# Slot experts: gate and up with stationary weights, the product comes out turned, two tiles ahead; normalisation moved among the gathers

### What does this kernel compute?

```python
def _L1_ffn_ref(x, w_router, w_fc, w_gate, w_proj):      # x is layernorm(h)
    cap = int(LOAD * K * max(1, T / E))                  # 64
    gate_probs = jax.nn.softmax(jnp.einsum('btc,ce->bte', x, w_router), axis=-1)
    top_k_probs, positions, indices, expert_inputs = jax.vmap(lambda xb, pb: _dispatch(xb, pb, cap))(x, gate_probs)
    ...
    gg = jnp.einsum('enc,ech->enh', expert_inputs, w_gate)
    h = jnp.einsum('enc,ech->enh', expert_inputs, w_fc)
    h = jax.nn.silu(gg) * h
    o = jnp.einsum('enh,ehc->enc', h, w_proj)
    ...
    y = jax.vmap(_collect)(expert_outputs, indices, positions, top_k_probs)
```

### What was edited?

Gate and up are formed with the weights stationary and the turned rows moving, in two halves of 128 columns, so that hidden channels lie on partitions; `turn_h` and `copy_h` go away, and VectorE writes `hT` (three buffers) directly. Gate and up run two tiles ahead of down. The normalised rows have four buffers instead of three. POOL does the normalisations of a coming pair among gathers instead of scatters, and the four of the first two pairs ahead of all scatters. The dispatch is spread over 19 steps instead of 15 and starts 2 steps earlier; sums come 6 steps later (`ADD_AT`).

```diff
-    ADD_AT = 4
+    ADD_AT = 10
...
-        return 0 if p == 2 else (p - 3) * E2 + 12
+        return 0 if p == 2 else (p - 3) * E2 + 10
...
-        xs, xr_T = m.sb("xs", [P, 3, PT, D]), m.sb("xr_T", [P, 2, T])
+        xs, xr_T = m.sb("xs", [P, 4, PT, D]), m.sb("xr_T", [P, 2, T])
...
 # POOL
-            norm.power(nc, pool, 0)
-            norm.power(nc, pool, 1)
-            scatter(0, 0, 3)
-            norm.power(nc, pool, 2)
-            scatter(0, 3, 6)
-            norm.power(nc, pool, 3)
-            scatter(0, 6, PT)
-            scatter(1, 0, 4)
+            for b in range(4):
+                norm.power(nc, pool, b)
+            scatter(0, 0, PT)
+            scatter(1, 0, 3)
             norm.power(nc, pool, 4)
-            scatter(1, 4, 6)
+            scatter(1, 3, 5)
             norm.power(nc, pool, 5)
-            scatter(1, 6, PT)
+            scatter(1, 5, PT)
             norm.power(nc, pool, 6)
-            scatter(2, 0, 3)
             norm.power(nc, pool, 7)
-            scatter(2, 3, PT)
-            for j in range(1, PAIRS):
-                gather(j - 1)
-                p = j + 2
-                if p < PAIRS:
-                    scatter(p, 0, 3)
-                    if p + 1 < PAIRS:
-                        norm.power(nc, pool, 2 * p + 2)
-                    scatter(p, 3, 5)
-                    if p + 1 < PAIRS:
-                        norm.power(nc, pool, 2 * p + 3)
-                    scatter(p, 5, PT)
-            gather(PAIRS - 1)
+            scatter(2, 0, PT)
+            for j in range(PAIRS):
+                gather(j, 0, 3)
+                if j + 4 < PAIRS:
+                    norm.power(nc, pool, 2 * j + 8)
+                gather(j, 3, 5)
+                if j + 4 < PAIRS:
+                    norm.power(nc, pool, 2 * j + 9)
+                gather(j, 5, PT)
+                if j + 3 < PAIRS:
+                    scatter(j + 3, 0, PT)
...
 # TensorE
                 if n >= 2:
-                    pe.wait_ge(hs_ready, n - 1)
-                for c in range(2):
-                    mm = nc.tensor.matmul(pG[n % 2][:, 0:2 * I2], xT[:, n % 2, c, :], wgu[:, e, c, :], start=c == 0, stop=c == 1)
+                    pe.wait_ge(hT_ready, n - 1)
+                for w in range(2):
+                    for c in range(2):
+                        mm = nc.tensor.matmul(pG[n % 2][:, w * P:(w + 1) * P], wgu[:, e, c, w * I2:(w + 1) * I2], xT[:, n % 2, c, :],
+                                              start=c == 0, stop=c == 1)
...
             for n in range(N):
+                if n + 3 < N:
+                    turn(n + 3)
                 if n + 2 < N:
-                    turn(n + 2)
-                turn_h(n)
-                if n + 1 < N:
-                    gate_up(n + 1)
+                    gate_up(n + 2)
                 down(n)
...
 # ScalarE: copy_h(n) goes; copy_x(n + 3), silu(n + 2), copy_o(n)
...
 # VectorE
             for p in range(2):
-                for k in range(15):
+                for k in range(5):
+                    ahead(p, k)
+            for p in range(2):
+                for k in range(6, 19):
                     ahead(p, k)
             gated(0)
+            gated(1)
             for n in range(N):
-                for k in range(15):
+                if n + 2 < N:
+                    gated(n + 2)
+                for k in range(19):
                     p = pair_at(n, k)
                     if p is not None:
                         ahead(p, k)
                 t = summed_tile(n)
                 if t is not None:
                     add(t)
-                if n + 1 < N:
-                    gated(n + 1)
```

More of the change, by code:

```diff
@@ L1943, in top2_experts @@
         xt, o, got_rows = m.sb("xt", [P, XT, D]), m.sb("o", [P, 4, D]), m.sb("got_rows", [P, GR, 2, D])
-        xT, gs, hs, hT = m.sb("xT", [P, 2, 2, P]), m.sb("gs", [P, 2, I2]), m.sb("hs", [P, 2, I2]), m.sb("hT", [P, 2, P])
+        xT, gs, hT = m.sb("xT", [P, 2, 2, P]), m.sb("gs", [P, 2, P]), m.sb("hT", [P, 3, P])
         norm = Norm(m)
@@ L1948, in top2_experts @@
         names = ("loaded", "consts_in", "flag_set", "consts_ready", "xn_ready", "r_turned", "r_copied", "lg_full", "lg_read", "step", "exp_done",
-                 "hot_ready", "counted", "count_read", "slots_ready", "scattered", "x_turned", "xT_ready", "gu_full", "silu_ready", "hs_ready",
-                 "h_turned", "hT_ready", "down_full", "o_ready", "summed", "stored")
+                 "hot_ready", "counted", "count_read", "slots_ready", "scattered", "x_turned", "xT_ready", "gu_full", "silu_ready",
+                 "hT_ready", "down_full", "o_ready", "summed", "stored")
         (loaded, consts_in, flag_set, consts_ready, xn_ready, r_turned, r_copied, lg_full, lg_read, step, exp_done,
-         hot_ready, counted, count_read, slots_ready, scattered, x_turned, xT_ready, gu_full, silu_ready, hs_ready,
-         h_turned, hT_ready, down_full, o_ready, summed, stored) = (m.sem(x) for x in names)
+         hot_ready, counted, count_read, slots_ready, scattered, x_turned, xT_ready, gu_full, silu_ready,
+         hT_ready, down_full, o_ready, summed, stored) = (m.sem(x) for x in names)
         o_out, w_in = ([m.sem(f"{x}{k}") for k in range(4)] for x in ("o_out", "w_in"))
@@ L1968, in summed_tile @@
         def summed_tile(n):
-            j, u = n // E2 - 1, n % E2 - ADD_AT
-            return j * PT + u if j >= 0 and 0 <= u < PT else None
+            j, u = divmod(n - E2 - ADD_AT, E2)
+            return j * PT + u if j >= 0 and u < PT else None
+        rest = range(sum(summed_tile(n) is not None for n in range(N)), TILES)
         @block.sync
@@ L2000, in _ @@
                     store(t)
-            for t in range((PAIRS - 1) * PT, TILES):
+            for t in rest:
                 store(t)
@@ L2015, in scatter, with gather @@
                         nc.gpsimd.indirect_dma_start(S["slots_x"][0:(p + 1) * PAIR_ROWS, :], bass.IndirectOffsetOnAxis(ap=write_slot[:, c, t:t + 1], axis=0),
[L2016 to L2021, removed]
+                                                     xs[:, p % 4, u, :], None, bounds_check=(p + 1) * PAIR_ROWS - 1, oob_is_err=False).then_inc(scattered, 16)
+            def gather(p, a, z):
+                if a == 0:
+                    for k in range(4):
+                        pool.wait_ge(o_out[k], 64 * (p + 1))
+                for t in range(p * PT + a, p * PT + z):
                     if t >= GR:
@@ L2071, in turn_row @@
                 for t in range(TPB):
-                    mm = nc.tensor.transpose(pR[:, t * P:(t + 1) * P], xs[:, b // 2 % 3, b % 2 * TPB + t, c * P:(c + 1) * P], ident[:, :])
+                    mm = nc.tensor.transpose(pR[:, t * P:(t + 1) * P], xs[:, b // 2 % 4, b % 2 * TPB + t, c * P:(c + 1) * P], ident[:, :])
                 mm.then_inc(r_turned, 1)
@@ L2103, in gate_up, with down @@
                 if n >= 2:
-                    pe.wait_ge(hs_ready, n - 1)
-                for c in range(2):
-                    mm = nc.tensor.matmul(pG[n % 2][:, 0:2 * I2], xT[:, n % 2, c, :], wgu[:, e, c, :], start=c == 0, stop=c == 1)
+                    pe.wait_ge(hT_ready, n - 1)
[3 more added lines that the diff above has]
+                                              start=c == 0, stop=c == 1)
                 mm.then_inc(gu_full, 1)
-            def turn_h(n):
-                pe.wait_ge(hs_ready, n + 1)
+            def down(n):
+                pe.wait_ge(hT_ready, n + 1)
                 if n >= 2:
                     pe.wait_ge(o_ready, n - 1)
[L2113 to L2117, removed]
+                nc.tensor.matmul(pD[n % 2][:, 0:D], hT[:, n % 3, :], wd[:, n % E2, :], start=True, stop=True).then_inc(down_full, 1)
             pe.wait_ge(loaded, 32)
[L2120 to L2125, removed]
+            for b in range(2):
+                for c in range(2):
+                    turn_row(b, c)
+                logits(b)
+            count(0)
+            for b in range(2, 4):
+                for c in range(2):
+                    turn_row(b, c)
+                logits(b)
+            count(1)
             turn(0)
@@ L2128, in _ @@
             gate_up(0)
+            turn(2)
+            gate_up(1)
             for n in range(N):
+                if n + 3 < N:
+                    turn(n + 3)
                 if n + 2 < N:
-                    turn(n + 2)
-                turn_h(n)
-                if n + 1 < N:
-                    gate_up(n + 1)
+                    gate_up(n + 2)
                 down(n)
-                for k, half, c in ((1, 0, 0), (2, 0, 1), (3, 1, 0), (4, 1, 1)):
+                for k, half, c in ((3, 0, 0), (4, 0, 1), (6, 1, 0), (7, 1, 1)):
                     p = pair_at(n, k)
                     if p is not None:
-                        if half and c == 0:
-                            logits(2 * p)
                         turn_row(2 * p + half, c)
[L2142 to L2145, removed]
+                for k, half in ((5, 0), (8, 1)):
```

(55 more changed lines are left out.)

### What did one profiled run look like?

One profiled execution on the slowest core, in us unless ns is written; L12 is line 12 of the kernel. 1 busy time (PEld: TensorE's weight loads), 2 busy tenths in 40 slices (PEclk: granted clock), 3 DMA queues, 4 the chain that ended last, 5 costly groups with the idle time before them and its releaser, 6 DMA issues. The chain is left out here.

```text
span 3714.9 us, 59218 instructions
## 1 busy us (share of the span) xinstructions
PE 3200.5 (86%) x21384; PEld 1846.5 (50%) x21389; DVE 1887.1 (51%) x3731; ACT 1404.8 (38%) x2194; POOL 1098.2 (30%) x1100
## 2 busy tenths in 40 slices
PE   6858999999979999798999955799999999657875
PEld 6533445444436655455666622444444444245664
DVE  2136777677644543111111166588877776334543
ACT  2224555555522214121222252244444444224453
POOL 0057777777610006100000071000000000046774
PEclk9978999999989999898999987699999998669997
DMA  0000000000004003525331126000000000114555
GB/s 19 27 0 1 1 1 1 1 1 1 1 14 143 1 1 125 187 100 179 113 106 53 41 86 216 1 1 1 1 1 1 1 1 1 71 49 134 174 181 164
DMA packets 139371, 204.68 MB, mean 55 GB/s; under 512 B 21000, under 2 KB 117479, under 8 KB 134490
## 3 DMA queue, kind: packets, MB, share of 16 engines
q1 hardware_dynamic: 87897, 114.36, 9.3%
q0 software_dynamic: 23040, 56.40, 4.8%
q10 hardware_dynamic: 28224, 30.95, 2.5%
HBM read 119.53 MB, written 92.84 MB: 57 GB/s over the span
## 5 line engine op out<-in xcount | busy, mean ns | idle before, releaser
L482 ACT ACTIVATE dif_prob<-dif_score 128x2048 f32<-128x2048 f32 (+1 forms) x192 | 306.3, 1595 | 308.6 <-PE dif_score L554 308.5
L442 POOL TENSOR_TENSOR dif_rr<-dif_ss,dif_rms_half_neg 128x16 f32<-128x16 f32 x128 | 386.4, 3019 | 10.0
L1880 ACT ACTIVATE ma_prob<-ma_score 102x2048 f32<-102x2048 f32 x128 | 240.5, 1879 | 317.6 <-PE ma_score L1592 317.6
L363 DVE RECIPROCAL dif_rden<-dif_den 128x512 f32<-128x512 f32 x64 | 214.7, 3355 | 201.0 <-PE dif_den L568 200.9
L722 DVE TENSOR_TENSOR ro_hs<-ro_gs,ro_pU 128x512 f32<-128x512 f32 x96 | 66.0, 687 | 451.4 <-ACT ro_gs L692 451.4
L1731 DVE TENSOR_REDUCE ma_qtok<-ma_score 128x8 f32<-128x1632 f32 x128 | 237.8, 1858 | 74.4 <-PE ma_score L1583 74.2
L450 POOL TENSOR_SCALAR_AFFINE_SELECT dif_prob<-dif_prob 128x512 f32<-128x512 f32 x256 | 183.2, 730 | 238.3 <-ACT dif_prob L482 238.3
L774 POOL TENSOR_TENSOR ma_var<-ma_mv,ma_eps 128x4 f32<-128x4 f32 x16 | 3.2, 199 | 774.6 <-DVE ma_mv L770 774.6
L568 PE MATMUL dif_o<-dif_prob,dif_v 128*32 128x512 f32 (+3 forms) x2048 | 195.1, 453 | 26.4 <-DVE dif_yh L365 21.8
L648 PE MATMUL ro_pG<-t_rows,ro_xT 128*128 x384 | 186.7, 609 | 27.1 <-DMA t_rows<-in_ro_gu_dram 27.1
L554 PE MATMUL dif_score<-dif_turned 16*128 16x512 f32 (+3 forms) x2048 | 194.2, 471 | 10.4 <-ACT dif_prob L482 8.0
(11 more groups left out here) (300 smaller groups left out, 6292.7 us busy)
## 6 DMA issues: line engine op xcount, KB each, us to landing
t_rows<-in_ro_gu_dram SPq DMA_DIRECT2D x32, 1024.0 KB, 5.2
t_rows<-in_ro_down_dram POOLq DMA_DIRECT2D x32, 512.0 KB, 4.4
scratch_slots_x<-ma_zeros SPq DMA_DIRECT2D x16, 1024.0 KB, 10.8
se_xt<-scratch_slots_x SPq DMA_DIRECT2D x128, 128.0 KB, 2.6
scratch_slots_y<-se_o SPq DMA_DIRECT2D x128, 128.0 KB, 2.3
scratch_sorted_x<-sh_zeros SPq DMA_DIRECT2D x12, 1024.0 KB, 10.7
scratch_sorted_y<-t_rows ACTq DMA_DIRECT2D x96, 128.0 KB, 1.7
t_rows<-scratch_sorted_x ACTq DMA_DIRECT2D x92, 128.0 KB, 2.1
```

The lines of the kernel that those rows point to most:

```text
L363: nc.vector.reciprocal(rden[:, :], den[:, :]).then_inc(rden_ready, 1)
L442: nc.gpsimd.tensor_tensor(rr[:, c], ss[:, c], half_neg[:, :], ALU.pow).then_inc(rms_ready, 1)
L482: nc.scalar.activation(prob[:, s, :, 0:WIDTH[s]], score[:, :, 0:WIDTH[s]], ACT.Exp, scale=HD ** 0.5).then_inc(exp_done, 1)
L1880: nc.scalar.activation(prob[0:HALF_KEEP, kc, :, :], score[0:HALF_KEEP, :, :], ACT.Exp, scale=HD ** -0.5).then_inc(exp_done, 1)
```

### How long did it take before?

| | |
|---|---|
| time, median of 3 (lowest to highest) | 3707.66 us (3698.39 to 3718.06) |
| profiled execution, its span | 3716.47 us, 3714.9 us |
| granted clock, whole span | 0.926 |
| busy in the span: PE, DVE, ACT, POOL | 3200.5, 1887.1, 1404.8, 1098.2 us |
| the changed stage: first tile's gate and up, last | 3306.4 us, 3681.6 us |
| busy in 3500 to 3540 us: PE, DVE, ACT, POOL | 32.25, 18.67, 19.28, 30.55 us |
| granted clock in 3500 to 3540 us | 0.87 |

### What was predicted before the run?

The prediction took POOL, more than TensorE, to bound the last stage. Its terms, 22 (loop) + 15 (start) + 18 (end) = 55 us, taken from 3707.7 us gave 3653 us, 8 in 10 between 3627 and 3688.

### What happened to the run time?

Faster: a run takes 1.2% less time than it did.

The changed kernel takes 3664.97 us (median of 4 runs, 3657.56 to 3674.64) against 3706.64 us before: ratio 0.9879, 95% interval 0.9861 to 0.9898. That is 41.7 us less; 55 had been forecast.

What follows compares the result with a forecast made beforehand.

Steps and rivals of the forecast that it cites:

- POOL sets the pace of the loop: Last stage: POOL, issuing the indirect DMAs, bounds more than TensorE; its work is about 42.8 us per pair of batches.
- TensorE's own step: Gate and up on TensorE: eight passes of 128 columns take about 1.2 us at most, against 1.03 us for four of 256.
- The ring of normalisation, slots and scatters: Loop: POOL waits for slots whose making starts only after its own next scatters; about 5 us a pair lost.
- The loop's 22 us: Loop: POOL runs without a break from first gather to last scatter, saving about 22 us over four to five pairs.
- The start's 15 us: Start: four normalisations precede the scatters, pair 1's slots are ready when POOL is free, pair 2 follows; 15 us saved.
- The end's 18 us: End: shorter tiles running two ahead return about half of POOL's waits for stored results (30.5 us) and sums (4.6 us).
- the way to slower: TensorE, waiting for POOL, falls to the lower clock; a pair lasts about 60 us, total near 3770 us; chance of slower 0.04.

### Why was the prediction right in the whole and wrong in its terms?

**The main cause.** The change saves 41.7 us (3706.64 to 3664.97 us, ratio 0.9879, 0.9861 to 0.9898) because two lists were reordered: VectorE adds a pair's results six tiles later, and POOL normalises coming pairs among its gathers. With the tile part taken back, so that POOL's order (with the fourth buffer and the new plan of the dispatch) and the later sums were left, the kernel took 3669.99 us (0.9885, 0.9859 to 0.9910), and 34.0 of the 41.0 us that the stage gained were still there. With the later sums alone, the kernel before took 3688.34 us (0.9942, 0.9922 to 0.9962), 22.2 us of the stage. The new order of POOL with its plan of the dispatch, by the difference of these two kernels, brings 34.0 - 22.2 = 11.8 us; it was not run with the sums as early as before. The tile part, stationary weights and two tiles ahead, brings the last 7 us of the stage by its rows (the totals with and without it, 3664.97 and 3669.99 us, have overlapping intervals), and 8.0 us when added alone to the kernel before (3701.39 us, 0.9982, 0.9972 to 0.9991).

**POOL sets the pace of the loop: held.** The prediction said that POOL, not TensorE, bounds the stage. A pair went from 47.85 to 44.5 us by the normalisations' rows. In 120 us of the loop POOL's busy time grew from 88.91 to 93.47 us while that of TensorE's matmuls fell from 99.01 to 91.86, and over the whole kernel POOL's stayed the same. In a pair of the changed loop POOL goes from one instruction to the next without a wait over half a microsecond; the gaps of about 0.30 us between its DMAs count as idle, so the busy share understates how long POOL is taken up. The Trainium skill, Perfetto Trace Analysis, section "Identifying the Most-Contended Engine", judges GpSimd by its busy share, but TensorE by the matmul work done against its peak and by the busy share of its weight loads, not by that of its matmuls. The trace agrees as far as it was read so: the weight loads were busy 78.59 us of the 120 before and 82.28 after, below POOL's 88.91 and 93.47. TensorE's own step held too: eight passes of 128 columns were put at 1.2 us at most and took 1.06.

**The ring of normalisation, slots and scatters: held, but the order alone does not bring all of the loop's gain.** The prediction said that about 5 us a pair were lost because POOL waits for slots whose making starts only after its own next scatters. Before, that wait was 4.01 us in each of the late pairs; with the change POOL has no wait of a microsecond left in the loop. The rival, that shorter tiles would shorten the ring by themselves, fell: with the tile part alone a pair still took 47.8 to 48.0 us. From the first gather of pair 0 to that of pair 5 the kernel before took 231.9 us, with the later sums alone 226.6, with the new order added to them 219.9, and with the shorter tiles as well 218.6. So 5.3 of the 13.3 us came from the sums, 6.7 from the order and 1.3 from the tiles.

**The loop's 22 us: mis-sized, 13.3.** The forecast was 47.85 - 42.8, about 5 us a pair, over four to five pairs. Two steps failed. The 47.85 us were read from two late pairs and taken for all, but, from first gather to first gather, the first two pairs before took 44.8 and 46.3 us. And the pair after takes 44.5 us, not POOL's summed 42.8: from one first scatter to the next first gather 21.0 us pass (3482.56 to 3503.60 us), and the gathers with both normalisations take 23.7 us (3458.83 to 3482.56 us), without a wait over half a microsecond, where the prediction had 20.4 and 22.4.

**The start's 15 us: mis-sized, 5.4.** The prediction had the first four normalisations, now ahead of all scatters, bring the slots of pair 1 sooner, and pair 2 follow. The mechanism was there: pair 1's first scatter came 9.4 us sooner (68.1 to 58.7 us into the stage). But the prediction let "pair 2 follow" and passed over what the same diff does to it: its dispatch got 19 steps in place of 15, and POOL stood 17.27 us for its slots. With pair 2 put back on 15 steps that wait was 1.34 us, the first gather came 10.8 us sooner, and the kernel took 3657.61 us (0.9858, 0.9839 to 0.9877). 5.4 + 10.8 = 16.2 us: the forecast gain was there and two thirds of it were given back.

**The end's 18 us: about right (22.3) for a wrong reason.** The prediction gave it to shorter tiles that run two ahead. Those brought 6.8 us of it (82.0 us with the old tile, 75.2 with the new). 16.3 us came from the sums: VectorE stood up to 8.36 us at the sum of an earlier pair, with the gating of the next tile, whose silu was long done, behind it in the list, and TensorE with it; so the last two pairs were stored late, and POOL waited 15.70 and 14.48 us for them. With the later sums alone these waits were 4.51 and 9.54 us; with the whole change but the old tiles the last was 11.45 us, and with the whole change 4.36. The prediction did not mention the changed step of the sums at all, though it was in the diff. What it did name brought, by difference, 41.0 - 22.2 = 18.8 us of its 55, which would have left the kernel near 3688 us, the upper edge of its range; that the time lies well inside is in part luck.

**The sums are also a condition of the order.** With the changed kernel's sums at step 7 in place of 10 the time was 3723.64 us (1.0028, 1.0013 to 1.0042), all gain lost and more: the sums got ahead of the statistics in VectorE's list, and POOL, which needs these statistics in the middle of its gathers, waited 6.41 and 6.69 us in a pair. What the parts bring is therefore not a plain sum in every order: the new order with early sums is worse than the old order.

**The clock: the way to slower did not come.** The granted clock in the loop was 0.91 before and 0.93 after, nearer to the level of 2.4 GHz than to 1.2 in both.

### What carries over to other kernels?

When one engine's list holds both the steady work and sums that wait for a far DMA, look in the timeline for steady work that is ready behind a standing wait: moving the wait a few steps later cost one number here and brought half of the gain. Before counting on a new order of one engine, walk through every list that meets it and ask which instruction now stands in front of the one it waits for; the same order was worth 12 us or cost the whole gain, by three steps of another engine. Read a loop's period over all its turns, and go through each constant of a diff, before a term is sized.

### What did the runs show of the hardware?

- Eight fp32 passes of 128 columns, each with its own load of 128x128 weights, took 1.06 us on TensorE, as long as four passes of 256 columns (1.03 us): the doubled number of weight loads did not show in the time (granted clock 0.90 in 3610 to 3618 us of the changed kernel, 1.00 in 3474 to 3478 us of the one before).
- An indirect DMA of 128 rows held POOL about 1 us (means of 967 to 1013 ns for scatters and gathers in all seven kernels), with about 0.30 us to the next. The Trainium skill, DMA: Bandwidth & Descriptors, section "SWDGE vs HWDGE vs iDMA", says that a core of GpSimd computes the descriptors of such DMAs in software; no run here shows how they are made.
